# Score operands of 128 rows, the last 32 zeroed once a stage, in place of 96

### What does this kernel compute?

```python
def attention(q, k, v, mask):
    scores = jnp.einsum('bhqd,bhkd->bhqk', q, k) / jnp.sqrt(jnp.float32(HD))
    scores = scores * mask - 10000.0 * (1.0 - mask)
    probs = jax.nn.softmax(scores, axis=-1)
    return jnp.einsum('bhqk,bhkd->bhqd', probs, v)
...
# grouped
scores = jnp.einsum('bkgld,bksd->bkgls', q, k) * scale
scores = scores + encoder_attention_mask[:, :, None, :, :]
attn = jax.nn.softmax(scores, axis=-1)
out = jnp.einsum('bkgls,bksd->bkgld', attn, v)
```

### Which lines change?

The two stacked operands get 128 rows in place of 96, and the matmuls, which take the whole height of these tiles, then run over 128 rows. GpSimd zeroes both tiles whole at the start of each attention stage, ahead of what else it zeroes; SyncE waits for that before its first stacking DMA. The DMAs write rows 0 to 95, as before.

```diff
-    q_stack, k_stack = (sb(n, [K, D // ROWS, TOKENS], F32R) for n in ("q_stack", "k_stack"))
+    q_stack, k_stack = (sb(n, [P, D // ROWS, TOKENS], F32R) for n in ("q_stack", "k_stack"))
...
-        sp_passed dve_passed""", w_in=w_in, enc_loaded=enc_loaded, stacked=stacked)
+        stack_padded sp_passed dve_passed""", w_in=w_in, enc_loaded=enc_loaded, stacked=stacked)
...
                 load_chunks(sp, chunks, ring, s, chunk_end[key_order[1]], None)
+                sp.wait_ge(s.stack_padded, 2)
                 for u in order:
                     stack(u, p)
...
+        for stack_of in (q_stack, k_stack):
+            nc.gpsimd.memset(stack_of[:, :, :].bitcast(F32), 0.0).then_inc(s.stack_padded, 1)
         if small:
             nc.gpsimd.memset(k_bias[:, :], 0.0).then_inc(s.k_bias_zero, 1)
             nc.gpsimd.memset(w_hi[:, :, D:2 * D].bitcast(F32), 0.0).then_inc(s.weight_zero, 1)
```

### What does the profiler show before the change?

How to read it: one execution, slowest core, us unless ns; L and a number is a source line. 1 busy time by engine, 2 the same in 40 slices (tenths; PEclk the granted TensorE clock), 3 DMA queues, 4 the chain that set the end, 5 groups by cost and what they waited for, 6 DMA issues and landing times. The chain is left out here.

```text
span 1814.4 us, 37954 instructions
## 1 busy us (share of the span) xinstructions
PE 1545.6 (85%) x11264; PEld 1308.9 (72%) x11264; DVE 1324.9 (73%) x4139; ACT 1084.5 (60%) x3241; POOL 659.6 (36%) x599
## 2 busy tenths in 40 slices
PE   4889999985888888985599999997699889989981
PEld 4677777755777677763499999997678778777861
DVE  4888888865788788884766666655487778777886
ACT  3677676753666666663533333333487778777881
POOL 0444444440444443441000000001266556555673
PEclk9899999986999999997799999998799989989996
DMA  7223222205333233322400000002322222222102
GB/s 251 75 64 78 68 76 67 76 21 175 87 82 81 79 87 86 82 61 66 139 1 1 0 0 0 0 1 78 99 63 63 71 73 55 65 70 78 48 24 105
DMA packets 125327, 122.21 MB, mean 67 GB/s; under 512 B 26208, under 2 KB 105952, under 8 KB 125152
## 3 DMA queue, kind: packets, MB, share of 16 engines
q1 hardware_dynamic: 125152, 120.23, 23.8%
HBM read 40.46 MB, written 4.19 MB: 25 GB/s over the span
## 5 line engine op out<-in xcount | busy, mean ns | idle before, releaser
L421 POOL TENSOR_TENSOR gqa_prob<-gqa_prob,gqa_inv 128x512 f32<-128x512 f32 x256 | 264.3, 1043 | 222.7 <-DVE gqa_inv L747 220.0
L473 ACT ACTIVATE gqa_prob<-gqa_prob,gqa_neg_max 128x256 f32<-128x256 f32 x512 | 254.5, 500 | 49.6 <-DVE gqa_neg_max L756 49.3
L421 POOL TENSOR_TENSOR cross_prob<-cross_prob,cross_inv 128x512 f32<-128x512 f32 x128 | 142.6, 1114 | 244.9 <-DVE cross_inv L747 244.9
L756 DVE CUSTOM_DVE_ANT_0 gqa_prob<-bank,gqa_masks 128x256 f32<-128x256 f32 x512 | 194.4, 417 | 39.3 <-PE bank L563 25.9
L421 POOL TENSOR_TENSOR self_prob<-self_prob,self_inv 128x512 f32<-128x512 f32 x128 | 141.6, 1107 | 216.7 <-DVE self_inv L747 216.7
L952 ACT ACTIVATE mlp_ring<-bank,mlp_b_col 128x256 f32<-128x256 f32 x128 | 60.9, 476 | 208.9 <-DVE mlp_hid_lo L1047 122.7
L473 ACT ACTIVATE self_prob<-self_prob,self_neg_max 128x256 f32<-128x256 f32 x256 | 128.2, 503 | 76.0 <-DVE self_neg_max L756 75.8
L574 PE MATMUL bank<-ident,gqa_prob 128*128 128x128 f32 x1024 | 160.5, 281 | 10.0 <-issue 4.1
L473 ACT ACTIVATE cross_prob<-cross_prob,cross_neg_max 128x256 f32<-128x256 f32 x256 | 127.9, 503 | 51.0 <-DVE cross_neg_max L756 50.6
L563 PE MATMUL bank<-gqa_k_stack,gqa_q_stack 96*128 96x256 f32 x512 | 129.9, 337 | 30.9 <-DVE gqa_neg_max L756 28.6
L92 PE MATMUL bank<-mlp_xt_hi,mlp_w_hi 128*128 128x256 f32 x512 | 145.5, 284 | 8.1 <-DVE mlp_xt_lo L1081 8.1
(11 more groups left out here) (191 smaller groups left out, 5004.1 us busy)
## 6 DMA issues: line engine op xcount, KB each, us to landing
self_k_stack<-self_part_hi SPq DMA_DIRECT2D x128, 64.0 KB, 2.0
self_q_stack<-self_part_hi SPq DMA_DIRECT2D x128, 64.0 KB, 2.0
cross_q_stack<-cross_part_hi SPq DMA_DIRECT2D x128, 64.0 KB, 2.0
cross_k_stack<-cross_part_hi SPq DMA_DIRECT2D x128, 64.0 KB, 2.0
mlp_ring<-in_L_xattn_w SPq DMA_DIRECT2D x32, 256.0 KB, 4.3
gqa_q_stack<-gqa_part_hi SPq DMA_DIRECT2D x128, 64.0 KB, 2.0
gqa_k_stack<-gqa_part_hi SPq DMA_DIRECT2D x128, 64.0 KB, 2.0
x<-in_x SPq DMA_DIRECT2D x8, 512.0 KB, 8.0
```

Source lines behind the costliest of these rows:

```text
L421: nc.gpsimd.tensor_tensor(pr, pr, inv[:, u % PROBS, :].rearrange("p (t a) -> p t a", a=1) .broadcast_to([P, TOK, TOKENS]), ALU.mult).then_ ...
L473: ins = nc.scalar.activation(pr, pr, ACT.Exp, bias=neg_max[:, u % PROBS, h:h + 1], scale=-1.0, accum_out=sums[:, u % PROBS, h:h + 1])
L756: ins = nc.vector.tensor_tensor_reduce(out=prob[:, t % PROBS, h, :], in0=src, in1=offset[:, buf, h, :], scale=1.0, scalar=BIG, op0=ALU.add ...
```

### How long did it take before?

| what | value |
|---|---|
| time, median of 3 runs | 1814.65 us (1814.03 to 1819.17) |
| span of the profiled execution | 1814.4 us |
| PE (matmul) busy | 1545.6 us, 85% |
| PEld (weight load) busy | 1308.9 us, 72% |
| DVE (VectorE) busy | 1324.9 us, 73% |
| ACT (ScalarE) busy | 1084.5 us, 60% |
| POOL (GpSimd) busy | 659.6 us, 36% |

### What was expected?

The prediction took TensorE to bound the attention stages in steady state, score matmuls paced by columns. Rows added nothing and the grouped stage's two memsets 7.1 us: 1814.65 + 7.1 = 1821.7 us, range 1817 to 1825.

### What happened to the run time?

New time over old: 1.003, so close to no change.

Over 20 runs of each the kernel takes 1818.77 us (median, 1814.14 to 1825.80) against 1813.55 us before (1808.72 to 1822.22). The ratio is 1.003, with a 95% interval of 1.0018 to 1.0042: slower by 3.3 to 7.6 us, 5.2 us between the medians.

What follows compares the result with a forecast made beforehand.

Steps and rivals of the forecast that it cites:

- The matmuls cost the same at 128 rows as at 96: Attention score matmuls: paced by columns, so 32 more rows take nothing from the 1,024 matmuls and add nothing.
- The rival, that 96 rows cost 80 ns a pair: Score matmuls: 80 ns falls away in each of 512 pairs, 41 us, about 1781 us; faster by over 0.3%: chance 0.15.
- The size of a memset: GpSimd, start of each attention stage: one memset of 4,096 elements a row takes about 3.55 us, both 7.1 us.
- The first two stages have the time free: Starts of the first two attention stages: GpSimd has the two memsets' 7.1 us free there.
- the 25.49 us of idle time: Cross stage: GpSimd's next operation stood idle 25.49 us before a DMA released it, taken as room for the memsets.
- One for one, and nothing takes it back: Grouped-query stage start: the whole prologue shifts by 7.1 us with TensorE idle, and nothing later takes it back.

### Why was the prediction right?

The forecast was 1821.7 us, slower by 7.1 us, with a range from 1817 to 1825; the kernel takes 1818.77 us, 5.2 us more than before, with an interval of the ratio from 1.0018 to 1.0042 (3.3 to 7.6 us). Direction and cause were right. The size was a little too large: the prediction gave the best chance, 0.68, to slower by over 0.3%, and the measured 0.29% lies just short of that, with an interval (0.18% to 0.42%) on both sides of it. The main cause of the outcome is that GpSimd zeroes the two stacked operands ahead of its other memsets at the start of the grouped stage, while the other engines wait, themselves or through VectorE, for what it zeroes after them: that start, up to the first score matmul, grew from 34.20 to 40.56 us. With the same memsets and the same 128-row score matmuls, but the zeroing put behind GpSimd's other duties of that start, it was 33.48 us long and the kernel took 1813.10 us against 1813.72.

- **The matmuls cost the same at 128 rows as at 96.** This was argued from a 96-row load of 190 ns, from a shortest 96-row matmul that took no longer than the shortest 128-row one of the MLP (the prediction writes 278 ns; the row has 277 ns for both), and from the 0.23 us between the first load of a score pair and the load behind it. It held: with 128 rows the same load takes 190 ns and the same three loads start within 0.23 us. With the memsets in place but score matmuls over 96 rows, the kernel was still slower, at a ratio of 1.0028 (1.0011 to 1.0046). The Trainium skill, TensorE: Matmul & The Clock Gate, section LDWEIGHTS (loading the stationary operand), says that a load's time goes by its columns and not by its rows; the trace agrees, with 186 ns for the shortest score load, of 128 columns, at 96 and at 128 rows.
- **The rival, that 96 rows cost 80 ns a pair.** The median score matmul took 363 ns and the median 128-row matmul of the MLP 283 ns, and if rows were the reason, 41 us would have been won. After the change the median score matmul takes 362 ns, at 128 rows; the 80 ns have nothing to do with the rows. In the one pair looked at, in the kernel before, it is the first of the two matmuls whose record is long, 0.36 us: it is noted as started 0.03 us after its own load (231.71 after 231.68), where the matmul behind the pair starts 0.12 us after its load (232.03 after 231.91).
- **The size of a memset.** 3.55 us was worked out from one of half the size; it measured 3.51.
- **The first two stages have the time free.** They did: their first score matmuls came 40.80 and 34.10 us after the stages' starts, 40.80 and 34.02 before. But the margin was smaller than the 25.49 us of idle time that the prediction names: GpSimd's next operation came 10.1 us after the cross stage's start, the rest of that idle time lay in the stage before, and after the change 3.21 us of waiting were left. And the prediction looked only at GpSimd. In the cross stage two small operations of VectorE, 0.17 us each, took 2.30 and 2.23 us beside a memset; that this cost nothing is luck, owed to a wait of 3.37 us for a DMA that followed, of which 1.48 were left.
- **One for one, and nothing takes it back.** The prediction put the shift of the grouped stage's start at the length of both memsets. The start grew by 6.36 us, not 7.1. The first load and VectorE's first copy moved by 6.89 us each (two memsets of 3.51 us that overlap by a little); and so did the first projection matmul of TensorE, to 16.29 us after the start from 9.40. From there to the first score it took 24.27 us at a granted clock of 0.81, where the profiled execution of before took 24.80 us at 0.77. That is the 0.5 us by which the growth falls short; it is not owed to the 128 rows, since with score matmuls over 96 rows and the memsets in place the clock there was 0.81 too. With four more memsets, 14.0 us, the first projection matmul came another 14.05 us later and the start was another 13.5 us longer; that kernel took 1838.20 us against 1815.90. Why the medians differ by 5.2 us and not by 6.4 is not shown; 6.4 lies within the interval.
- **The profiled pair of executions misleads.** In it the three long stretches of the attention stages are 8.4 us shorter after the change, 1254.60 against 1262.98 us in all, at a granted clock 0.01 to 0.02 higher. It is tempting to put that down to the 128 rows. But the same stretches took 1265.36 us with 128-row matmuls and the memsets of the grouped stage three times over, and 1261.14 us with the memsets in place and score matmuls over 96 rows: they scatter by more than the change is worth, and the medians of many runs decide. The kernel with 128 rows and its zeroing out of the way stands at 0.9996 of before (0.9984 to 1.0008), so the rows, together with what the moved zeroing may still cost, win at most 0.16% and cost at most 0.08%.

### What carries over to other kernels?

Where GpSimd zeroes something at the start of a stage, ahead of what other engines wait for, price it at its full length: 6.89 of the two memsets' 7.0 us arrived here. A buffer that is first needed 16 us into the stage, as these stacks are, should be zeroed last, not first. And look beside the queue as well: ask which of VectorE's operations run at the time of the memset. Moving the zeroing only behind GpSimd's other memsets left the start as long (40.28 us against 40.56), because two plain copies of VectorE then ran beside it.

Compare executions stretch by stretch, and only then against the medians: the fastest of twenty runs of the slower kernel was as fast as a typical run of the other.

### What did the runs show that was not expected?

In these runs a memset of GpSimd holds back a plain copy of VectorE for as long as it lasts: a copy of 128x512 in float32, about 0.4 us by itself, took 3.70 and 3.81 us beside memsets of 3.52 and 3.79 us. In the cross stage a copy of 16 elements a row took 2.30 us in place of 0.17, and an addition of a constant to as many took 2.23 us in place of 0.17. The record shows it as busy time of VectorE and not as a wait, so no list of waits names the memset. Not every operation was held. In the cross stage VectorE's aggregation of the moments (1.17 us) and its reciprocal (0.25 us), with one operand each, ran beside the memsets in the time they took before. Operations with two tensor operands were not held either: two products with the norm's scale, wholly beside a memset, took 1.41 us (1.42 before), and of two subtractions of the high part, together 1.28 us as before, the second ran wholly beside one in 0.68 us, in the kernel whose zeroing stands behind the scaling of the query bias.

The Trainium skill, SBUF — State Buffer, section Who interferes with whom, says that a copy of VectorE that uses both of its read ports and an instruction of GpSimd exclude each other for the whole length of the one that starts first, and that an operation with two inputs in SBUF meets only GpSimd instructions that read. The trace agrees with both on these rows: the copy, started 0.09 us after the memset, took 3.70 us, and the two products of two operands took 1.41 us beside a memset, which only writes. Which ports an operation used, no run here shows.
